# New orders of work for SyncE, TensorE, ScalarE and VectorE in a four-stage convolution kernel

**Profiler page.** How to read it: one execution, slowest core, us unless ns; L and a number is a source line. 1 busy time by engine, 2 the same in 40 slices (tenths; PEclk the granted TensorE clock), 3 DMA queues, 4 the chain that set the end, 5 groups by cost and what they waited for, 6 DMA issues and landing times. The chain is left out here.

```text
span 827.6 us, 11271 instructions; the slowest of 8 cores (819.4 to 827.6 us)
## 1 busy us (share of the span) xinstructions
PE 729.2 (88%) x4164; PEld 497.4 (60%) x4164; DVE 722.3 (87%) x674; ACT 540.9 (65%) x1097; POOL 1.8 (0%) x5
## 2 busy tenths in 40 slices
...
GB/s 229 135 1 1 1 68 209 106 98 181 93 20 71 145 224 21 78 148 125 92 42 75 185 94 35 102 210 79 19 80 164 98 78 103 187 101 1 21 20 40
...
## 3 DMA queue, kind: packets, MB, share of 16 engines
...
## 5 line engine op out<-in xcount | busy, mean ns | idle before, releaser
L1657 DVE TENSOR_TENSOR_SCAN hb<-da,hb 128x1570 f32<-128x1570 f32 (+2 forms) x88 | 285.6, 3274 | 0.9
L962 PEld LDWEIGHTS ps<-down_k,ys 121*128 121x128 f32 x1152 | 145.5, 200 | 26.5 <-DVE ys L1538 14.9
L962 PE MATMUL ps<-down_k,ys 121*128 121x66 f32 (+2 forms) x1152 | 149.6, 283 | 12.1 <-DVE ys L1538 11.5
L876 PE MATMUL ps<-pad,conv_w 128*128 128x392 f32 x432 | 153.2, 504 | 0.0
L940 PE MATMUL ps<-xt,up_k 123*121 123x256 f32 (+2 forms) x512 | 146.9, 428 | 7.0 <-ACT ys L1260 4.9
L1678 DVE TENSOR_TENSOR hb<-hb,c_t 128x3136 f32<-128x3136 f32 (+1 forms) x47 | 140.5, 3002 | 1.1 <-DMA c_t<-scr 0.9
L1260 ACT ACTIVATE ys<-ps 121x512 f32<-121x512 f32 x144 | 83.3, 592 | 75.6 <-PE ps L940 48.0
L1351 ACT ACTIVATE da<-dx_t,a_neg 128x784 f32<-128x784 f32 x128 | 113.8, 941 | 21.9 <-DVE hb L1657 16.8
L876 PEld LDWEIGHTS ps<-pad,conv_w 128*128 128x128 f32 x432 | 82.4, 194 | 61.2 <-issue 7.9
L940 PEld LDWEIGHTS ps<-xt,up_k 123*121 123x121 f32 x512 | 82.6, 190 | 46.8 <-ACT ys L1260 20.4
L1639 DVE TENSOR_TENSOR hb<-dx_t,b_t 128x3136 f32<-128x3136 f32 x32 | 108.9, 3418 | 1.9 <-PE ps L1066 1.7
...
## 6 DMA issues: line engine op xcount, KB each, us to landing
...
```

The costliest lines, as they stand in the source:

```text
L876: mm = nc.tensor.matmul(out, conv_w[:, c, tap, m * P:(m + 1) * P], pad[:, c, r0:r0 + HH // 2, tap % 3:tap % 3 + WW], start=False, stop=(i ...
L962: mm = nc.tensor.matmul(img(ps[:, reg, 0:17 * WW])[:, h + h0:h + h1, w + w0:w + w1], ys[0:KP, y % NY, at + n * P:at + (n + 1) * P], down_k ...
L1657: nc.vector.tensor_tensor_scan(h, a, b, 0.0, ALU.mult, ALU.add).then_inc(scan_done, 1)
```

**Timings so far.**

| | before |
|---|---|
| median of 3 runs | 827.55 us (827.04 to 831.28) |
| profiled execution, span of the slowest core | 827.6 us (cores 819.4 to 827.6) |
| TensorE matmul busy | 729.2 us, 88% |
| VectorE busy | 722.3 us, 87% |
| ScalarE busy | 540.9 us, 65% |
| mean granted TensorE clock by core | 0.940 to 0.956 |

**Task.**

```python
# x: (32, 256, 28, 28) float32; every stage adds to x
x = x + _L0_conv_ref(_gn(x), ...)   # mask from the centre of mass, relu, 3x3 convolution 256->256
x = x + _L1_conv_ref(_gn(x), ...)   # 12-tap filter up by 2, bias, leaky relu, clip, filter down by 2
x = x + _L2_conv_ref(_gn(x), ...)   # projection to 128, three scales (28, 14, 7), state-space scans, layer norm, gate, projection
x = x + _L3_conv_ref(_gn(x), ...)   # as L1

# inside L2, four scan branches of 16 states for each of 128 channels
def step(h, inp):
    da, dbx, c = inp
    h = h * da + dbx
    return (h, jnp.einsum('bdn,bn->bd', h, c))
```

**Patch.** Four strings are replaced, `SP_ORDER`, `PE_ORDER`, `ACT_ORDER` and `DVE_ORDER`. Every piece of work is still there, once, on the same engine, and the functions that emit the pieces are untouched. Parts of the diff, each cut to the lines around a place where the orders differ:

```diff
 SP_ORDER = """
-load.1@1 load.0@1 sx.0.2@0 bcw.0@0 bl.0@0 cl.0@0 sx.1.3@0 bcw.1@0 bl.1@0 sx.2.2@0 bcw.2@0 spill@0 cl.2@0 cl.1@0
+load.0@1 load.1@1 bcw.0@0 sx.0.2@0 bcw.1@0 bl.0@0 cl.0@0 bl.1@0 sx.1.3@0 cl.1@0 sx.2.0@0 spill@0 sx.2.3@0 bcw.2@0
...
 PE_ORDER = """
...
-down.1.1.7@0 down.1.1.8@0 gm1.3.1@0 gm2.3.1@0 f1@0 f2@0 f3@0 v.0@0 v.1@0 bc.0@0 conv.0.0@1 bc.1@0 conv.0.1@1
-conv.0.2@1 conv.0.3@1 v.2@0 yi.0@0 red.0@0 red.1@0 bc.2@0 conv.0.4@1 conv.0.5@1 z@0 conv.1.0@1 cen.0@0 conv.1.1@1
-var.0@0 conv.1.2@1 conv.1.3@1 conv.1.4@1 conv.1.5@1 yi.1@0 red.2@0 gm1.2.0@1 red.3@0 gm2.2.0@1 conv.2.0@1 cen.1@0
...
+down.1.1.8@0 gm2.0.1@1 gm1.3.1@0 gm2.3.1@0 f1@0 f2@0 f3@0 v.0@0 bc.0@0 conv.1.0@1 bc.1@0 v.1@0 conv.0.0@1 yi.0@0
+conv.0.1@1 v.2@0 conv.0.2@1 conv.0.3@1 red.0@0 red.1@0 conv.1.1@1 conv.1.2@1 bc.2@0 conv.1.3@1 conv.0.4@1 z@0
+conv.0.5@1 conv.1.4@1 conv.1.5@1 yi.1@0 gm1.2.0@1 cen.0@0 red.2@0 conv.3.0@1 var.0@0 red.3@0 conv.3.1@1 gm2.2.0@1
...
 ACT_ORDER = """
...
-ga.3.1@0 gn.3.1@0 relu.0@1 dist.1@1 f1e@0 f2e@0 f3e@0 ve.0@0 bce.0@0 ve.1@0 relu.1@1 da.0@0 bce.1@0 ve.2@0 da.1.0@0
-ev.0@0 bce.2@0 da.1.1@0 ze@0 ca.0@1 lc.0@0 lv.0@0 da.2.0@0 da.2.1@0 ca.1@1 gq.2.0@1 gv.2.0@1 ev.1@0 ga.2.0@1 gn.2.0@1
...
+gn.3.1@0 gn.0.1@1 f1e@0 relu.0@1 f2e@0 dist.1@1 f3e@0 ve.0@0 bce.0@0 relu.1@1 ve.1@0 bce.1@0 da.0@0 ve.2@0 da.1.0@0
+da.1.1@0 ev.0@0 bce.2@0 ca.0@1 ze@0 ca.1@1 da.2.0@0 lc.0@0 lv.0@0 gq.2.0@1 gv.2.0@1 ev.1@0 ga.2.0@1 da.2.1@0 gn.2.0@1
...
 DVE_ORDER = """
...
-cap.1.0.7@0 cap.1.0.8@0 cap.1.1.0@0 fin.1.0.0@0 fin.1.0.1@0 cap.1.1.1@0 cap.1.1.2@0 cap.1.1.3@0 cap.1.1.4@0
-cap.1.1.5@0 cap.1.1.6@0 cap.1.1.7@0 mr.0.0@1 mr.1.0@1 ms.0@1 mc.0@1 cap.1.1.8@0 fin.1.1.0@0 fin.1.1.1@0 mb.0@1 md.0@1
-mx.0@1 mr.0.1@1 mr.1.1@1 ms.1@1 mc.1@1 mb.1@1 md.1@1 mx.1@1 sp4.0@0 sp4.1@0 db.0@0 sc.0.0@0 sc.1.0@0 hc.0@0 hc.1@0
...
+cap.1.0.0@0 cap.1.0.1@0 cap.1.0.2@0 cap.1.0.3@0 kron.2@0 cap.1.0.4@0 cap.1.0.5@0 kron.3@0 cap.1.0.6@0 cap.1.0.7@0
+cap.1.0.8@0 fin.1.0.0@0 cap.1.1.0@0 fin.1.0.1@0 cap.1.1.1@0 cap.1.1.2@0 cap.1.1.3@0 cap.1.1.4@0 mr.0.0@1 cap.1.1.5@0
+mr.1.0@1 ms.0@1 cap.1.1.6@0 cap.1.1.7@0 cap.1.1.8@0 mc.0@1 mb.0@1 fin.1.1.0@0 fin.1.1.1@0 fold@0 md.0@1 mx.0@1
...
```

More of the change, by code:

```diff
@@ L127 @@
 SP_ORDER = """
-load.1@1 load.0@1 sx.0.2@0 bcw.0@0 bl.0@0 cl.0@0 sx.1.3@0 bcw.1@0 bl.1@0 sx.2.2@0 bcw.2@0 spill@0 cl.2@0 cl.1@0
[L129 to L137, removed]
+load.0@1 load.1@1 bcw.0@0 sx.0.2@0 bcw.1@0 bl.0@0 cl.0@0 bl.1@0 sx.1.3@0 cl.1@0 sx.2.0@0 spill@0 sx.2.3@0 bcw.2@0
+bl.3@0 bl.2@0 sx.2.1@0 sx.2.2@0 cl.3@0 cl.2@0 load.1@2 bl.4@0 cl.4@0 load.0@2 bl.5@0 sx.3.2@0 bl.6@0 cl.5@0 sx.3.0@0
+sx.3.1@0 bl.7@0 sx.3.3@0 cl.6@0 bl.8@0 bl.9@0 cl.7@0 bcw.0@1 spill@1 cl.8@0 cl.9@0 sx.0.2@1 bl.0@1 bcw.1@1 bl.1@1
+sx.1.3@1 cl.0@1 sx.2.2@1 sx.2.0@1 bcw.2@1 cl.1@1 back@0 sx.2.3@1 bl.2@1 cl.2@1 bl.3@1 sx.2.1@1 cl.4@1 cl.3@1 bl.4@1
+bl.5@1 bl.7@1 sx.3.1@1 sx.3.0@1 sx.3.3@1 bl.6@1 cl.5@1 sx.3.2@1 cl.7@1 cl.6@1 spill@2 load.0@3 bl.8@1 bl.9@1 load.1@3
+bcw.0@2 cl.9@1 bcw.1@2 cl.8@1 bl.1@2 bl.0@2 bcw.2@2 sx.0.2@2 cl.0@2 sx.1.3@2 bl.2@2 sx.2.2@2 store.0@0 store.1@0
+cl.1@2 bl.3@2 sx.2.0@2 sx.2.3@2 back@1 sx.2.1@2 bl.5@2 cl.2@2 bl.4@2 cl.3@2 bl.7@2 cl.4@2 sx.3.0@2 sx.3.1@2 bl.6@2
+cl.5@2 sx.3.2@2 sx.3.3@2 cl.6@2 cl.7@2 bl.8@2 cl.9@2 cl.8@2 bl.9@2 bcw.0@3 sx.0.2@3 cl.0@3 bcw.1@3 bl.0@3 sx.1.3@3
+bl.1@3 bcw.2@3 sx.2.3@3 bl.2@3 cl.1@3 sx.2.2@3 bl.3@3 sx.2.0@3 cl.2@3 sx.2.1@3 bl.4@3 bl.5@3 cl.4@3 cl.3@3 cl.5@3
+sx.3.0@3 sx.3.1@3 sx.3.3@3 bl.7@3 bl.6@3 sx.3.2@3 cl.7@3 store.0@1 store.1@1 back@2 cl.6@3 bl.8@3 bl.9@3 cl.8@3 cl.9@3
 store.0@2 store.1@2 store.0@3 store.1@3
@@ new lines @@
+conv.0.5@1 conv.1.4@1 conv.1.5@1 yi.1@0 gm1.2.0@1 cen.0@0 red.2@0 conv.3.0@1 var.0@0 red.3@0 conv.3.1@1 gm2.2.0@1
+conv.3.2@1 conv.2.0@1 turn.1.0.0@1 cen.1@0 conv.2.1@1 conv.2.2@1 turn.1.0.1@1 yi.2@0 turn.1.0.2@1 var.1@0 red.4@0
+conv.2.3@1 turn.1.0.3@1 conv.2.4@1 v.3@0 conv.3.3@1 up.1.0.0@1 conv.3.4@1 up.1.0.1@1 up.1.0.2@1 conv.2.5@1 conv.3.5@1
+red.5@0 up.1.0.3@1 down.1.0.0@1 down.1.0.1@1 gm1.0.0@2 up.1.0.4@1 gm1.2.1@1 gm2.0.0@2 up.1.0.5@1 gm2.2.1@1 up.1.0.6@1
+down.1.0.2@1 up.1.0.7@1 down.1.0.3@1 down.1.0.4@1 turn.1.1.0@1 up.1.0.8@1 gm1.0.1@2 down.1.0.5@1 turn.1.1.1@1
@@ new lines @@
+down.1.0.6@1 turn.1.1.2@1 gm2.0.1@2 down.1.0.7@1 turn.1.1.3@1 red.6@0 up.1.1.0@1 down.1.0.8@1 up.1.1.1@1 up.1.1.2@1
+up.1.1.3@1 up.1.1.4@1 down.1.1.0@1 red.7@0 up.1.1.5@1 down.1.1.1@1 down.1.1.2@1 down.1.1.3@1 up.1.1.6@1 up.1.1.7@1
+down.1.1.4@1 down.1.1.5@1 up.1.1.8@1 gm1.3.0@1 down.1.1.6@1 yi.3@0 cen.2@0 down.1.1.7@1 down.1.1.8@1 red.8@0 gm2.3.0@1
+var.2@0 gm1.3.1@1 conv.1.0@2 gm2.3.1@1 conv.0.0@2 f1@1 conv.1.1@2 red.9@0 conv.0.1@2 f2@1 f3@1 bc.0@1 v.0@1 conv.0.2@2
+conv.1.2@2 bc.1@1 v.1@1 conv.1.3@2 conv.0.3@2 conv.0.4@2 conv.0.5@2 v.2@1 conv.1.4@2 red.10@0 red.11@0 cen.3@0 yi.0@1
@@ new lines @@
+var.3@0 red.0@1 bc.2@1 red.1@1 conv.2.0@2 cen.0@1 conv.2.1@2 yi.1@1 var.0@1 conv.1.5@2 conv.2.2@2 bo.0@0 conv.2.3@2
+bo.1@0 gm1.2.0@2 red.2@1 z@1 conv.3.0@2 conv.3.1@2 gm2.2.0@2 conv.3.2@2 red.3@1 turn.1.0.0@2 turn.1.0.1@2 conv.3.3@2
+conv.2.4@2 turn.1.0.2@2 turn.1.0.3@2 conv.2.5@2 cen.1@1 up.1.0.0@2 up.1.0.1@2 gm1.1.1@0 conv.3.4@2 up.1.0.2@2
+up.1.0.3@2 var.1@1 gm1.1.0@0 conv.3.5@2 v.3@1 gm1.2.1@2 yi.2@1 red.4@1 gm2.2.1@2 up.1.0.4@2 down.1.0.0@2 down.1.0.1@2
+down.1.0.2@2 up.1.0.5@2 up.1.0.6@2 down.1.0.3@2 up.1.0.7@2 red.5@1 turn.1.1.0@2 turn.1.1.1@2 down.1.0.4@2 turn.1.1.2@2
@@ new lines @@
+up.1.0.8@2 down.1.0.5@2 turn.1.1.3@2 down.1.0.6@2 up.1.1.0@2 down.1.0.7@2 down.1.0.8@2 up.1.1.1@2 up.1.1.2@2
+up.1.1.3@2 up.1.1.4@2 down.1.1.0@2 down.1.1.1@2 down.1.1.2@2 gm1.3.0@2 up.1.1.5@2 up.1.1.6@2 down.1.1.3@2 up.1.1.7@2
+up.1.1.8@2 down.1.1.4@2 down.1.1.5@2 down.1.1.6@2 down.1.1.7@2 down.1.1.8@2 gm2.3.0@2 red.6@1 red.7@1 gm1.3.1@2
+cen.2@1 gm2.3.1@2 var.2@1 z@2 yi.3@1 f1@2 gm1.0.0@3 f2@2 gm2.1.0@0 f3@2 gm2.1.1@0 turn.0.0.0@0 turn.0.0.1@0 bc.0@2
+turn.0.0.2@0 red.8@1 gm1.0.1@3 turn.0.0.3@0 bc.1@2 red.9@1 turn.0.1.0@0 up.0.0.0@0 bc.2@2 turn.0.1.1@0 up.0.0.1@0
@@ new lines @@
+up.0.0.2@0 down.0.0.0@0 turn.0.1.2@0 up.0.0.3@0 gm2.0.0@3 down.0.0.1@0 up.0.0.4@0 v.0@2 up.0.0.5@0 down.0.0.2@0
+down.0.0.3@0 v.1@2 up.0.0.6@0 up.0.0.7@0 down.0.0.4@0 up.0.0.8@0 down.0.0.5@0 turn.0.1.3@0 gm2.0.1@3 up.0.1.0@0
+down.0.0.6@0 up.0.1.1@0 down.0.0.7@0 up.0.1.2@0 red.10@1 down.0.0.8@0 up.0.1.3@0 up.0.1.4@0 red.11@1 down.0.1.0@0
+up.0.1.5@0 down.0.1.1@0 cen.3@1 down.0.1.2@0 down.0.1.3@0 up.0.1.6@0 up.0.1.7@0 v.2@2 up.0.1.8@0 down.0.1.4@0 var.3@1
+down.0.1.5@0 down.0.1.6@0 down.0.1.7@0 down.0.1.8@0 yi.0@2 red.0@2 red.1@2 conv.0.0@3 conv.1.0@3 conv.0.1@3 conv.0.2@3
@@ new lines @@
+conv.0.3@3 conv.0.4@3 cen.0@2 conv.0.5@3 yi.1@2 var.0@2 conv.1.1@3 red.2@2 conv.1.2@3 conv.1.3@3 conv.1.4@3 conv.1.5@3
+red.3@2 gm1.2.0@3 conv.2.0@3 gm2.2.0@3 conv.3.0@3 yi.2@2 conv.3.1@3 turn.1.0.0@3 cen.1@2 conv.2.1@3 conv.3.2@3
+conv.2.2@3 turn.1.0.1@3 conv.3.3@3 red.4@2 turn.1.0.2@3 turn.1.0.3@3 red.5@2 var.1@2 conv.2.3@3 up.1.0.0@3 up.1.0.1@3
+v.3@2 conv.2.4@3 conv.2.5@3 up.1.0.2@3 bo.0@1 conv.3.4@3 up.1.0.3@3 conv.3.5@3 bo.1@1 gm1.2.1@3 down.1.0.0@3 gm2.2.1@3
+up.1.0.4@3 red.6@2 up.1.0.5@3 red.7@2 down.1.0.1@3 down.1.0.2@3 turn.1.1.0@3 turn.1.1.1@3 up.1.0.6@3 turn.1.1.2@3
@@ new lines @@
+down.1.0.3@3 down.1.0.4@3 down.1.0.5@3 turn.1.1.3@3 up.1.0.7@3 up.1.0.8@3 yi.3@2 up.1.1.0@3 up.1.1.1@3 down.1.0.6@3
+down.1.0.7@3 down.1.0.8@3 cen.2@2 up.1.1.2@3 down.1.1.0@3 up.1.1.3@3 up.1.1.4@3 red.8@2 gm1.3.0@3 up.1.1.5@3
+down.1.1.1@3 down.1.1.2@3 down.1.1.3@3 up.1.1.6@3 var.2@2 down.1.1.4@3 up.1.1.7@3 up.1.1.8@3 down.1.1.5@3 down.1.1.6@3
+down.1.1.7@3 down.1.1.8@3 gm2.3.0@3 red.9@2 gm1.3.1@3 gm2.3.1@3 gm1.1.1@1 f1@3 f2@3 f3@3 v.0@3 bc.0@3 bc.1@3 v.1@3
+red.10@2 v.2@3 red.11@2 yi.0@3 red.0@3 yi.1@3 cen.3@2 red.1@3 bc.2@3 cen.0@3 var.3@2 gm1.1.0@1 var.0@3 z@3 gm2.1.0@1
@@ new lines @@
+red.2@3 turn.0.0.0@1 turn.0.0.1@1 turn.0.0.2@1 red.3@3 turn.0.0.3@1 up.0.0.0@1 gm2.1.1@1 up.0.0.1@1 yi.2@3 up.0.0.2@1
+turn.0.1.0@1 turn.0.1.1@1 up.0.0.3@1 down.0.0.0@1 up.0.0.4@1 cen.1@3 turn.0.1.2@1 up.0.0.5@1 var.1@3 turn.0.1.3@1
+down.0.0.1@1 up.0.0.6@1 red.4@3 down.0.0.2@1 down.0.0.3@1 up.0.0.7@1 down.0.0.4@1 up.0.0.8@1 up.0.1.0@1 up.0.1.1@1
+down.0.0.5@1 down.0.0.6@1 up.0.1.2@1 down.0.0.7@1 red.5@3 v.3@3 up.0.1.3@1 down.0.0.8@1 down.0.1.0@1 up.0.1.4@1
+down.0.1.1@1 up.0.1.5@1 up.0.1.6@1 down.0.1.2@1 down.0.1.3@1 down.0.1.4@1 down.0.1.5@1 down.0.1.6@1 up.0.1.7@1
@@ new lines @@
+up.0.1.8@1 red.6@3 down.0.1.7@1 down.0.1.8@1 red.7@3 cen.2@3 var.2@3 bo.0@2 gm1.1.0@2 bo.1@2 gm2.1.0@2 yi.3@3 red.8@3
+turn.0.0.0@2 turn.0.0.1@2 turn.0.0.2@2 turn.0.0.3@2 gm1.1.1@2 up.0.0.0@2 up.0.0.1@2 up.0.0.2@2 gm2.1.1@2 up.0.0.3@2
+down.0.0.0@2 turn.0.1.0@2 up.0.0.4@2 down.0.0.1@2 turn.0.1.1@2 down.0.0.2@2 down.0.0.3@2 red.9@3 turn.0.1.2@2
+up.0.0.5@2 up.0.0.6@2 up.0.0.7@2 down.0.0.4@2 turn.0.1.3@2 down.0.0.5@2 down.0.0.6@2 up.0.0.8@2 up.0.1.0@2 up.0.1.1@2
+up.0.1.2@2 red.10@3 down.0.0.7@2 up.0.1.3@2 up.0.1.4@2 down.0.0.8@2 up.0.1.5@2 red.11@3 cen.3@3 var.3@3 down.0.1.0@2
@@ new lines @@
```

(37 more changed lines are left out.)

201 lines of the change are left out of this document (60 added, 141 removed).

**Effect.** Slower: a run takes 1.4% more time than it did.

| | before | after |
|---|---|---|
| median | 828.55 us (827.04 to 831.28, 4 runs) | 840.71 us (838.55 to 843.90, 4 runs) |
| ratio of the runs | | 1.0142, 95% interval 1.0110 to 1.0175 |
| profiled execution, slowest core | 827.6 us | 842.1 us (cores 833.2 to 842.1) |
| VectorE busy, slowest core | 722.3 us | 721.1 us |
| TensorE matmul busy, slowest core | 729.2 us | 736.4 us |

The account below looks back on a forecast made before the run. VectorE was taken to bound the kernel between 120 and 780 us, the first sample's chain before and TensorE behind. The sum 827.6 + 1.8 - 3 = 826.4 us gave a forecast of 826 us, range 816 to 837 us.

Parts of the forecast that it names:

- What is bounded by what: Whole kernel: first sample's chain through all engines sets the pace before 120 us, VectorE until 780 us, TensorE behind.
- The start of the first scan: Near 120 us: the spread, now behind an evacuation and its store, starts the scan about 1.8 us later.
- The mask pieces of the second sample: Before the first scan: mask pieces moved ahead fill idle VectorE and give no time back.
- The middle: 120 to 780 us: shorter runs of filters and paired convolution banks give back about a quarter of 12 us, 3 us.
- The one old wait that was named: In the middle: VectorE's 2.36 us wait for the last sums of a filter pass stays, its neighbours unchanged.
- The tail: After the last sample's closing: the work is the same, so the length should stay.
- The way to the other side: Middle: paired banks held longer, filter passes queue, VectorE waits 14.5 us more, 842 us; chance of slower 0.30.

**Why the prediction was wrong.**

Forecast were 826 us, no clear change, from 816 to 837 us. The change measured 840.7 us against 828.6 us, ratio 1.0142.

**What is bounded by what: right.** The prediction took VectorE to set the pace between the first scan and the end of the last sample's scans, and TensorE behind it. After the change VectorE has as much work as before (721.1 and 722.3 us) and idles 13.6 us more in the mean of the cores, and the cores' spans grow by 12.4 us. The main cause of the slowdown is this idle time: new waits of 0.3 to 3 us in front of 16 VectorE pieces between the first scan and the last scan product, 9.6 us net of the old waits that went. They come because pieces that VectorE needs stand later on other engines, or VectorE asks for them sooner.

**The start of the first scan, put at 1.8 us later: the size came near by luck, the path was another.** The prediction took the loss from the spread of the scan's input, which now stands behind a store. From the end of the first filter pass to the end of the first scan piece the change takes 1.5 us longer (26.3 us instead of 24.8 us, means of the cores). The store costs 0.2 us of it: the spread is issued 0.23 us behind the end of the product that it reads, and before the change it was 0.03 us. Most of the rest is ScalarE's, which the sum left out. The decays start 1.34 us after the spread has landed, where it was 0.02 us, since an evacuation that now stands ahead of them waits 2.1 to 3.8 us, by core, for a matmul that TensorE's new order puts behind convolution pieces. With the new orders up to the first scan alone and those convolution pieces left out, the decays start 0.02 us after the landing again.

**The mask pieces of the second sample, said to be free: nothing speaks against it.** Some were moved in between clips of the first filter pass, and the end of that pass comes 1.8 us later. But the pass was 3.2 us late already at the last clip ahead of the first moved mask piece, and the last mask piece ends 0.5 us before VectorE's product for the first scan can start (means of the cores). No run moves the mask pieces alone.

**The middle, put at 3 us gained: this is the step that failed.** The sum was a share of the idle time, a quarter of 12 us, with no piece named that would come earlier. VectorE's idle time there can shrink by 14.5 us at most, but it can grow without such a bound, and the share counted the one side alone. It grew: from the first scan to the last scan product by 9.6 us, 5.1 us of it in the last sample's scans. So the term of the sum that was put at -3 us measured about +10 us. The one old wait that was named, 2.36 us at the end of a filter pass and said to stay, went; it had been there on one core of eight only, and its neighbours on VectorE did change: a piece of the second sample's mixing, `mix.1.1@1`, now stands ahead of the pass's last clip. To find the sign, each VectorE piece's new place would have had to be laid against the places of its suppliers on TensorE and ScalarE. The plainest case was in the diff, on two engines: the sum that frees a scan buffer, `red.8@1`, went from ahead of `turn.0.0.0@0` to behind `turn.0.0.2@0`, with the filter's turns taking some 3 us of TensorE in between, and VectorE's product that the sum needs went behind two scans, so that 3.4 us instead of 10.0 us are left for the sum before VectorE asks for the buffer. VectorE waits 2.95 us for it.

**The tail, said to keep its length: right.** From the closing of the last sample to the end the mean is 49.7 us instead of 49.5 us.

**The way to the other side, 842 us by convolution banks that are held together: the time came, the reason didn't.** VectorE's waiting in the middle did about double, from 14.5 to 27 us on the slowest core. But with the pairing of the banks undone the changed kernel took 845.7 us, ratio 1.0215, slower than the change's 1.0142. With the pairing alone put into the kernel before it took 838.5 us, but there it was ScalarE that waited 7.31 us to evacuate a bank, with a layer norm step behind it in the queue, and VectorE's wait of 5.36 us for that step isn't in the changed kernel.

**What the runs showed of the cause.** The loss lies in separate stretches that add up: with the new orders only until the third sample was scanned the kernel took 834.6 us (ratio 1.0074), with the new orders only behind that point 835.4 us (1.0099), together 1.7% against 1.4% for the whole, within the intervals (in the mean of the cores' spans 4.9 and 3.8 us, of 12.4 us). My first theory for what happens within a stretch, that each wait belongs to one misplaced piece, did not hold where it was tried. With the two largest waits on TensorE's sums taken away by moving those sums forward the kernel took 848.3 us (1.0267): both waits vanished, 4.6 us, and one of 5.5 us at the next sum and 3.5 us at clips came instead. One of the two, with its wait of 1.8 us, went to ahead of the same piece as in the old order; the other went one piece further forward than it had stood, ahead of a group-norm sum, and its exact old place was not tried. The sums are part of a loop. VectorE's product releases TensorE's sum, the sum holds back the group norm and the turns behind it on TensorE, these hold back ScalarE, and ScalarE's evacuations hold back TensorE's next sum. A piece moved forward waits at the head of its queue, and everything behind it waits with it.

The Trainium skill, "Trainium Architecture — The Big Picture", section "Inside one NeuronCore", says that each engine has its own instruction stream and that the engines meet only through semaphores. The traces agree: a group norm whose inputs were ready idled ScalarE 3.15 us because TensorE's queue had a waiting sum ahead of it.

```profile
398.00:405.00 7.00, 4.61 (x19) 3.29 (x19) 6.68 (x3) 6.97 (x11) 0.00 (x0) 0.99 0.23 84
405.00:412.00 7.00, 4.85 (x24) 4.56 (x22) 7.00 (x3) 5.41 (x15) 0.00 (x0) 0.50 0.01 1
```

Columns are length, TensorE, its weight loads, VectorE, ScalarE and GpSimd busy, granted clock, DMA share and GB/s. TensorE was busy 4.61 of 7 us ahead of the fall, in gaps between waits for ScalarE, and then worked at 0.50 just where the sum was due. The kernel before stayed at full clock in the same work, on the same core, although TensorE was busy no more than that:

```profile
394.00:401.00 7.00, 4.31 (x13) 1.94 (x11) 7.00 (x3) 6.94 (x9) 0.00 (x0) 1.00 0.58 166
401.00:408.00 7.00, 5.34 (x44) 4.23 (x45) 6.97 (x4) 6.84 (x18) 0.00 (x0) 1.00 0.16 63
```

So these rows don't show what makes it fall. What it costs they do show: two turns of the filter took 2.04 us at 0.50, and 1.11 us on core 6 of the same execution at 1.00; the sum took 2.36 us, nearly all at 0.50, and 1.53 us in the kernel before. From the product's end at 409.4 to the sum's end TensorE did 6.5 us of work, which by such rows is an estimate of 3.9 us at full clock. So the clock may make up most of this one wait of 3 us, unless ScalarE had then held the turns. The time at the lower level grew most where VectorE's waits did: in the last sample's scans from 33 to 42 us, in the second sample's from 6 to 12 us. With the two sums moved it was 111 us in all. Whether the new orders cost time first by the waits or by the clock that fell with them stays open.

The page "TensorE: Matmul & The Clock Gate" of the Trainium skill, section "Terms", puts the penalty of such time at the time itself times (1 - K/N), where K of N clock pulses are granted, so one half here; for the 13 us more that gives an estimate of 6.7 us of TensorE's time. The trace agrees roughly on the half (1.11 us against 2.04 us for the two turns); no run here shows what the 6.7 us do to the kernel's time.

**What stays open.** It isn't known which of the four engines' orders costs what within a stretch, nor how much of the 12 us is the clock's. VectorE's new order alone in the last stretch took 864.3 us, more than all four together (835.4 us), and that measures the misfit of one new string with three old ones.
